# Last layer of a graph network: eight of eleven turned adjacency panels read from DRAM and added, in place of turning them on TensorE

**Trace summary.** How to read it: one execution, slowest core, us unless ns; L and a number is a source line. 1 busy time by engine, 2 the same in 40 slices (tenths; PEclk the granted TensorE clock), 3 DMA queues, 4 the chain that set the end, 5 groups by cost and what they waited for, 6 DMA issues and landing times.

```text
span 946.0 us, 10422 instructions
## 1 busy us (share of the span) xinstructions
PE 818.9 (87%) x3735; PEld 654.1 (69%) x3735; DVE 619.5 (65%) x1215; ACT 361.6 (38%) x536; POOL 124.2 (13%) x156
## 2 busy tenths in 40 slices
PE   2766899998979988978898797988887989999997
PEld 2644688886757777766676675766666778877875
DVE  6476999965558877236777788887897964530000
ACT  4655332322122222146888783025555623320000
POOL 2400100000000000000000000013556600002350
PEclk9986999999898999979899898999889999999999
DMA  8911547552320111356256565510213446526772
GB/s 289 302 48 47 221 184 270 188 201 115 146 79 27 42 46 46 97 211 205 89 178 205 197 237 172 182 52 23 68 61 103 147 123 186 163 56 231 268 258 101
DMA packets 72930, 138.72 MB, mean 147 GB/s; under 512 B 6444, under 2 KB 42512, under 8 KB 68636
## 3 DMA queue, kind: packets, MB, share of 16 engines
q1 hardware_dynamic: 72860, 137.90, 42.7%
HBM read 91.76 MB, written 46.13 MB: 146 GB/s over the span
## 4 chain that ended last, share of the span: by engine, by line
PE 49%; DVE 25%; ACT 14%; DMA 5%; issue 4%; DVEq 1%; SPq 1%; POOL 1%; ACTq 0%; POOLq 0%
PE ACC L1980 26%; ACT X L1052 9%; PE ACC L1998 7%; DVE cand L1558 3%; DVE X L1568 3%; PE BIG L1964 3%; DMA out_dram<-STG 3%; PE BIG L1952 2%; PE ACC L1898 2%; DVE X L1586 2%; PE BIG L1915 2%; PE BIG L2092 2%; PE ACC L2184 2%; DVE E L1638 2%; DVE state L1313 1%
## 5 line engine op out<-in xcount | busy, mean ns | idle before, releaser
L1980 PE MATMUL ACC<-XA,PAN 128*128 128x512 f32 (+3 forms) x1452 | 355.5, 403 | 15.7 <-DMA PAN<-panels_d 7.1
L1980 PEld LDWEIGHTS ACC<-XA,PAN 128*128 128x128 f32 (+3 forms) x1452 | 271.8, 190 | 82.3 <-issue 10.4
L1402 DVE SCALAR_TENSOR_TENSOR X<-E,state 128x1354 bf16<-128x1354 f32 (+1 forms) x75 | 118.9, 1630 | 0.1
L1052 ACT ACTIVATE X<-E,state 128x1354 bf16<-128x1354 f32 (+1 forms) x70 | 98.8, 1414 | 14.0 <-DVE state L1454 14.0
L1980 PE MATMUL ACC<-XB,PAN 128*128 128x512 f32 (+3 forms) x363 | 83.1, 390 | 0.5 <-DMA PAN<-panels_d 0.5
L1980 PEld LDWEIGHTS ACC<-XB,PAN 128*128 128x128 f32 (+3 forms) x363 | 66.5, 184 | 17.0 <-DMA PAN<-panels_d 1.4
L966 ACT CAST PAN<-BIG 128x1408 fp32r<-128x1408 f32 x33 | 43.9, 1330 | 74.0 <-PE BIG L1964 74.0
L2184 PE MATMUL ACC<-XB,PAN 128*128 128x512 f32 (+3 forms) x242 | 65.8, 433 | 0.0
L758 POOL TENSOR_TENSOR STG<-STG,AR 128x512 f32<-128x512 f32 x8 | 10.3, 1285 | 412.7 <-DMA STG<-in_x_dram 410.4
L2092 PE MATMUL BIG<-PAN,TR 128*128 128x512 f32 (+1 forms) x216 | 55.5, 420 | 9.0 <-ACT E L927 3.3
L2184 PEld LDWEIGHTS ACC<-XB,PAN 128*128 128x128 f32 (+3 forms) x242 | 50.8, 211 | 12.8
(11 more groups left out here) (262 smaller groups left out, 1076.3 us busy)
## 6 DMA issues: line engine op xcount, KB each, us to landing
PAN<-panels_d SPq DMA_DIRECT2D x22, 1408.0 KB, 6.3
panels_d<-PAN SPq DMA_DIRECT2D x11, 1408.0 KB, 5.6
AR<-in_adj_dram SPq DMA_DIRECT2D x10, 677.0 KB, 5.9
E<-in_adj_dram SPq DMA_DIRECT2D x10, 677.0 KB
E<-in_adj_dram SPq DMA_DIRECT2D x10, 640.0 KB
ht_d<-XB SPq DMA_DIRECT2D x22, 256.0 KB, 3.6
XB<-ht_d SPq DMA_DIRECT2D x11, 512.0 KB, 4.5
xat_d<-XB SPq DMA_DIRECT2D x11, 512.0 KB, 3.5
```

What stands on the lines that cost most here:

```text
L1052: last = nc.scalar.activation(X[0:R, N + 8:2 * N + 8].bitcast(BF16)[:, o:o + N], Et(i), f, bias=minus_try[0:R, i:i + 1], accum_out=out_[0: ...
L1402: nc.vector.scalar_tensor_tensor(out=scratch(len(evaluated))[0:R, :], in0=Et(i), scalar=t_try[0:R, i:i + 1], in1=Et(i), op0=ALU.is_gt, op1 ...
L1980: last = nc.tensor.matmul(acc[0:R, :], pan(slot, ph)[0:c, k * P:k * P + R], nat(rhs, rh, k), start=(m == 0), stop=(m == n - 1))
```

**Old kernel.**

| | before |
|---|---|
| median of 3 runs | 946.06 us (943.81 to 947.67) |
| the profiled execution, its own time | 947.79 us |
| span of its profile | 946.0 us |
| PE busy (TensorE matmul) | 818.9 us, 87% |
| PEld busy (weight load) | 654.1 us, 69% |
| DVE busy (VectorE) | 619.5 us, 65% |
| ACT busy (ScalarE) | 361.6 us, 38% |
| POOL busy (GpSimd) | 124.2 us, 13% |
| DMA | 138.72 MB, mean 147 GB/s |

**Computes.**

```python
def adjacent_mat(adj):
    adj = adj + jnp.eye(adj.shape[0], dtype=adj.dtype)
    deg = jnp.sum(adj, axis=1)
    dinv = jnp.where(deg > 0, deg ** (-0.5), 0.0).astype(adj.dtype)
    return dinv[:, None] * adj * dinv[None, :]

# first layer, one of its two steps: R is row-normalised (adj + I)
Xf = R @ Xf

# last layer
h = jnp.maximum(_layernorm(x, axis=-1), 0.0)
adj2 = adjacent_mat((adj + adj.T) * 0.5)
x = x + (adj @ adj2) @ h        # computed as adj @ (adj2 @ h)
```

**Change tried.** Tiles 0 to 2 are made as before. For tiles 3 to 10 the load of rows of adj is replaced by a load of both halves of the stored panel of adj + I (1408 KB in place of 677 KB), `panel_of_adj2` is no longer called, and `both_add` adds the two halves in SBUF, then the columns, then I (the stored panel has one I already). The row buffers become twice as wide, the column buffers move behind the buffers of the last three tiles of the first layer, and their first two loads wait for later tiles of that layer. The load of the row or panel buffer of tile i, for i from 2, waits until tile i - 2 is summed, and the columns until its low half is made.

```diff
--- before.py
+++ after.py
@@ -258,12 +258,21 @@
             return STG[0:rows(i), slot * D:(slot + 1) * D]
 
 
+        PT = NT - 3
+        RT = 3
+
         def row2(i):
-            o = (i % 2) * NW
+            o = (i % 2) * 2 * NW
             return E[0:rows(i), o:o + N]
 
+        def turned2(i, half):
+            o = (i % 2) * 2 * NW + half * NW
+            return E[:, o:o + NW]
+
+        COL2 = 4 * NW + 3 * (NT - PT) * D
+
         def col2(i):
-            o = (2 + i % 2) * NW
+            o = COL2 + (i % 2) * NW
             return E[:, o:o + NW]
 
 
@@ -282,8 +291,6 @@
                 b = (m - NT) % 2
             o = NW + m
             return BIG[b][0:1, o:o + 1]
-
-        PT = NT - 3
 
         x_loaded = [sem(f"x_loaded{i}") for i in range(NT)]
         w_loaded = sem("w_loaded")
@@ -645,11 +652,18 @@
                 if i < 2:
 
                     sp.wait_ge(panel_turned, 2 * NT + -(-4 * NW // N))
+                    sp.dma_start(row2(i), adj[span(i), :]).then_inc(row2_loaded[i % 2], 16)
+
+                    sp.wait_ge(panel_turned, 2 * NT + -(-(COL2 + (i + 1) * NW) // N))
+                elif i < RT:
+                    sp.wait_ge(both_summed, i - 1)
+                    sp.dma_start(row2(i), adj[span(i), :]).then_inc(row2_loaded[i % 2], 16)
                 else:
-                    sp.wait_ge(panel_turned, 3 * NT + i - 1)
+                    sp.wait_ge(both_summed, i - 1)
+                    sp.dma_start(E[:, (i % 2) * 2 * NW:(i % 2 + 1) * 2 * NW], panels_d[i]).then_inc(row2_loaded[i % 2], 16)
+                if i >= 2:
                     sp.wait_ge(panel_high, 3 * NT + i - 1)
                     sp.wait_ge(panel_low, 3 * NT + i - 1)
-                sp.dma_start(row2(i), adj[span(i), :]).then_inc(row2_loaded[i % 2], 16)
                 c = col2(i).rearrange("p (k c) -> p k c", c=P)
                 sp.dma_start(c[:, 0:NT - 1, 0:rows(i)],
                              adj[0:FULL, span(i)].rearrange("(k p) c -> p k c", p=P)).then_inc(row2_loaded[i % 2], 16)
@@ -1740,16 +1754,21 @@
 
             def both_add(i):
                 p = 3 * NT + i
-                dve.wait_ge(panel_turned, p + 1)
                 dve.wait_ge(row2_loaded[i % 2], 48 * uses(i))
+                if i < RT:
+                    dve.wait_ge(panel_turned, p + 1)
+                    turned = BIG[p % 2][:, 0:NW]
+                else:
+                    turned = turned2(i, 0)
+                    link(nc.vector.tensor_tensor(turned, turned, turned2(i, 1), ALU.add))
                 c = col2(i).rearrange("p (k c) -> p k c", c=P)
-                b = BIG[p % 2][:, 0:NW].rearrange("p (k c) -> p k c", c=P)
+                b = turned.rearrange("p (k c) -> p k c", c=P)
                 R = rows(i)
                 nc.vector.tensor_tensor(c[:, 0:NT - 1, 0:R], b[:, 0:NT - 1, 0:R], c[:, 0:NT - 1, 0:R], ALU.add)
                 link(nc.vector.tensor_tensor(c[0:LAST, NT - 1, 0:R], b[0:LAST, NT - 1, 0:R], c[0:LAST, NT - 1, 0:R],
                                              ALU.add))
-                nc.vector.scalar_tensor_tensor(out=c[0:R, i, 0:R], in0=ident[0:R, 0:R], scalar=2.0, in1=c[0:R, i, 0:R],
-                                               op0=ALU.mult, op1=ALU.add).then_inc(both_summed, 1)
+                nc.vector.scalar_tensor_tensor(out=c[0:R, i, 0:R], in0=ident[0:R, 0:R], scalar=2.0 if i < RT else 1.0,
+                                               in1=c[0:R, i, 0:R], op0=ALU.mult, op1=ALU.add).then_inc(both_summed, 1)
 
             def both_low(i):
                 p = 3 * NT + i
@@ -2218,8 +2237,6 @@
                     last.then_inc(product_made, 1)
             for i in range(2, NT):
                 p = 3 * NT + i
-                if i + 1 < NT:
-                    panel_of_adj2(i + 1)
                 pe.wait_ge(panel_high, p + 1)
                 pe.wait_ge(panel_low, p + 1)
                 pe.wait_ge(product_read, p - 1)
```

**Estimate beforehand.** TensorE was taken to bound the changed stage; 9.6 + 1.0 - 1.0 - 3 = 6.6 us saved, or up to 9.5, taken as 7.5, gave 938.6 us, 8 times in 10 between 935.5 and 943.0.

**Outcome.** The kernel now needs 1.1% less time.

| | before | after |
|---|---|---|
| median | 947.04 us (10 runs, 943.81 to 951.63) | 936.75 us (10 runs, 932.21 to 940.65) |
| ratio | 1 | 0.9889, 95% interval 0.9871 to 0.9907 |
| the profiled execution, its own time | 947.79 us | 936.64 us |
| span of its profile | 946.0 us | 934.8 us |
| PE busy | 818.9 us | 811.0 us |

The ratio of 0.9889 means (1 - 0.9889) x 947.04 = 10.5 us less, with an interval of 8.8 to 12.2 us. The kernel is faster by about 1.1%.

What follows compares the result with a forecast made beforehand.

Steps and rivals of the forecast that it cites:

- The turns: TensorE, tiles 3 to 10: removing eight turns of adj tiles at 1.20 us each saves 9.6 us.
- The wait for the last load: End of the changed stage: TensorE's wait of about 1 us for tile 10's column load, 11.35 us long, may go.
- The low half of panel 2: Ahead of product 2: its low half, made until 778.74, is no longer hidden by turn 3; about 1.0 us lost.
- VectorE and the DMA engines fit: Each tile: 7.3 us on VectorE and ScalarE and about 6.5 us of DMA fit into TensorE's 7.53 us.
- the rival by which loads would land too late: Loads land over 9 us after issue, a tile takes 9.3 us, time about 951 us; slower at all: chance 0.06.
- The last tile: Tile 10: columns land at about 836, product 10 starts near 842 instead of 839, returning about 3 us.
- The final stage shifts as a whole: Final stage, after the changed one: it should move as a whole; no separate gain or loss was given.

**Why the prediction was right, and where it missed.**

**The outcome.** The forecast was 938.6 us, 7.5 us less than the 946.06 us of the first three runs. The measured gain is 10.5 us (8.8 to 12.2), so the forecast gain was too small. The time of 936.75 us still lies in the forecast range of 935.5 to 943.0, and its width helped: 10.5 us less than 946.06 is 935.6 us, at its edge.

**The cause.** The gain of 10.5 us (8.8 to 12.2) comes from TensorE, which sets the time of the stage that forms adj + adj.T + 2I and multiplies with it. It had 1.20 us of turning and 7.53 us of product a tile, and for tiles 3 to 10 now has the product alone. With everything of the change kept but the turns put back on TensorE, on data that nobody uses, the stage, from the turn of tile 2 to the first matmul of the final stage, took 82.4 us, 8.2 us more than with the change (74.3) and 1.2 us less than without it (83.6), and the kernel took 0.9987 of the time before (0.9969 to 1.0005). With only four tiles taken from stored panels the stage was 5.7 us shorter than before, and the kernel took 0.9935 of the time (0.9911 to 0.9958).

**The turns: right.** Eight turns at 1.20 us were put at 9.6 us. The trace of the kernel before has 7 x 1.20 + 0.93 = 9.3 us; the last tile has 74 rows and its turn is shorter.

**The wait for the last load: right in size, wrong in its cause.** Before the change TensorE waited 1.05 us for the load of tile 10, and that is gone. The prediction took the slow transfer, 11.35 us from issue to landing, for the columns with their packets of 296 bytes. It was the 74 rows: while they ran, the DMA engines' share was 0.13, 2 of 16, at 54 GB/s, and the last column packets came behind them. With those rows cut into transfers of 64 and 10 rows, and the columns left as they were, the traffic of the tile ended at 834 us in place of 840, and the wait was gone. The 1 us came out right all the same, since without a turn of tile 10 TensorE no longer waits for any load to turn it; the wrong cause did its harm in the last tile, below. On these rows bears a rule of the Trainium skill (DMA: Bandwidth & Descriptors, "Why a DMA increments its semaphore by 16 and not by 1"): the number of engines is the largest one up to 16 that divides the slowest dimension of both sides. By it 74 rows give 2 engines, and the trace agrees (a share of 0.13 is 2.1 of 16); for 64 and 10 rows it gives 16 and 10, and the traces show no more than that the share then stood at 0.73 and above from 829 to 833 us.

**The low half of panel 2: right.** TensorE was to lose about 1.0 us ahead of the product of tile 2, since the turn of tile 3 no longer hides VectorE's low half. The trace shows 1.16 us, put down to that subtraction.

**VectorE and the DMA engines fit: right, and VectorE barely.** The prediction had 7.3 us a tile on VectorE and ScalarE; the trace has 7.26, against TensorE's 7.53. It had 6.5 us for the DMA engines; the trace has a share of 0.88 of 7.25 us, 6.4 us, and VectorE waited for no transfer. So the rival by which loads would land too late did not come up. Its price, 9.3 us a tile from loads that land over 9 us after their issue, does not follow from its condition either: with two buffers and 6.7 us of work, a load of 9 us gives (9 + 6.7) / 2 = 7.9 us a tile, less than the 8.73 of before, and 9.3 us would take a load of 11.9. How little room was left showed when one more addition of 1.65 us a tile was put on VectorE: a tile then took 8.90 us, TensorE waited some 1.15 us ahead of each product but the last, and the kernel took 1.0007 of the time before, so the whole gain was gone.

**The last tile: the term that was mis-sized.** The prediction gave back 3 us: the columns of tile 10 were to be issued at about 824 us and to land at about 836, by the 11.35 us of the kernel before, and the product of tile 10 was to wait for them from 839 to 842. It measured 0. The issue of the columns, the additions and the low half of tile 10 in the kernel after:

```profile
820.52 0.38 SPq L668 DMA_DIRECT2D E<-in_adj_dram  x1
828.21 1.62 DVE L1763 TENSOR_TENSOR E<-E 128x1408 f32<-128x1408 f32 x1
832.64 1.63 DVE L1776 TENSOR_TENSOR PAN<-E,PAN 128x1408 fp32r<-128x1408 f32 x1 [1.44 <-ACT PAN L1144]
```

and the windows in which its transfers end (DMA share and GB/s at the right):

```profile
824.00:825.00 1.00, 1.00 (x6) 0.84 (x5) 0.60 (x3) 0.34 (x1) 0.00 (x0) 1.00 0.31 71
825.00:826.00 1.00, 1.00 (x7) 0.81 (x6) 0.00 (x0) 1.00 (x2) 0.00 (x0) 1.00 0.01 3
```

The transfers were over by about 825 us, some 5 us after the issue and not 11.35. VectorE began the addition at 828.21 straight behind its earlier work, and the low half was ready at about 834.3, while TensorE came to product 10 at 837.3 (777.04 + 8 x 7.53). The slow row transfer no longer exists for that tile: the change replaces it by a stored panel of 128 partitions. The start was off too. The prediction let VectorE make one low half every 7.53 us, TensorE's pace, but it ran at its own 7.26 us. So the low half of tile 8, which frees the buffer, came 0.27 x 6 = 1.6 us earlier than by TensorE's pace; the other 1.9 us between 824 and 820.52 lie ahead of the turn of tile 2 and shift TensorE as well. The 1.6 us alone would have left some 1.4 of the 3 us; the duration alone takes all of them.

With this term the sum was 6.6 us; the forecast took 7.5, so 2.1 of the 3 us stood in it. Without it the sum is 9.6 + 1.0 - 1.0 = 9.6 us, near the 9.4 us that the stage shows and inside the interval of the measured gain. The 1.1 us between the stage's 9.4 and the 10.5 of the medians is less than that interval and has no cause here.

**The final stage shifts as a whole: right.** It took 90.1 us before and 90.2 us after; in the four other profiles it took 89.7 to 91.7 us, so equal means within some 2 us.

**What the two spans differ by beyond this.** The profile after is 11.2 us shorter, 9.4 of them in the stage. Of the rest 1.6 us are one group of 18 matmuls behind an idle time of 3.24 us on TensorE. In that stretch the mean granted clock was 0.71 before, with 0.50 (1.2 GHz, the lower of the two levels) from 767 to 770 us, and 1.00 (2.4 GHz) after. Nothing shows this to be an effect of the change: of the other four profiles three had that group in 4.4 us, the kernel before with its last rows in two transfers among them, and the changed kernel with the turns put back had it in 6.94 us. Besides, the turn of tile 2 starts between 767.31 and 772.46 us in the six profiles, and this group explains 2.5 us of that at most; the rest was not looked into. So single spans of these kernels can't be compared to 1 us, and the stage is compared from the turn of tile 2 on.

**What to carry to other kernels.**

Where one engine sets the time of a stage, work moved off it is worth its own length, up to the next engine's cycle: count that cycle with the waits in it (here 7.26 us of VectorE with 1.44 us of waiting for ScalarE, against 7.53), since it tells what room is left. Moving the addition was free here, a second one would have cost all. Let each engine run at its own cycle in the forecast, since a faster one frees its buffers earlier than the slowest one's pace says. When a duration is carried over from the trace to the changed kernel, find out first which of the transfers behind one semaphore it belongs to; the DMA share of windows of 1 us hints at it, a run that splits one of the transfers shows it, and the slow one may be the one that the change removes.

**What the runs showed of the hardware.**

- A load of 74 rows of 1354 floats (391 KB) ran at a DMA share of 0.13 and 54 GB/s until about 837 us from an issue at 828, and column packets behind it ended at 840; with its rows as 64 and 10 all traffic of the tile ended at 834.
- Additions in SBUF of 128 x 1408 float32 took 1.62 us, and one of 128 x 1280 took 1.49 us whether its first input lay in PSUM (before) or in SBUF (after).
- DMA traffic at a share of 0.88 and 291 GB/s beside it left the matmuls (7.53 us for 33) and VectorE's instructions as long as they were.
- Behind the same idle time of about 3.2 us on TensorE, the granted clock of the next 18 matmuls was 0.71 and 0.60 in two of six profiles (5.97 and 6.94 us) and 1.00 in four (4.40 to 4.42 us).
